# A decoder layer on one core: the preparation of the first token group spread over its head pairs, and its first tokens in two halves

## The chip, the core and the metric

One core of a Trainium2 chip runs the whole kernel. The metric is the device time of one execution in microseconds.

## The reference

A decoder layer over 16 sequences of 128 tokens with 256 channels, in three parts, each followed by an addition and a layer norm: decayed linear attention with 16 heads of 128, a recurrent mixing with a context, and a mixture of 8 experts. What matters here is the first part:

```python
qkv = silu(x @ w_qkv.T)                    # 16 heads, each q, k, v of 128
diag_decay = where(idx >= 0, exp(-s * idx), 0)
o = (q @ k.T * diag_decay) @ v             # block by block, with a carried state
o = norm_w * (o * rsqrt(mean(o * o) + eps))
y = (sigmoid(x @ w_gate.T) * o) @ w_out.T
```

The kernel computes the attention of a whole sequence with one decay matrix of 128 x 128 for each head.

## The kernel before, in words

**Tiling.** The tokens are cut into 4 groups of 4 sequences (512 tokens), and the 16 heads into 8 pairs (`NP`). A pair of a group is one step `it`; the first part is 4 x 8 such steps. All products are made of two parts of each operand, a leading part that is rounded (fp32r) and the rest: lead x lead, lead x rest, rest x lead. So each operand is "split": a cast (the lead) and a subtraction (the rest).

**A pair on TensorE** (`pair`, L985), in this order: `values` of the first two sequences (12 products of 256 columns, L866), `scores` of head 0 (L878), the gate's projection g0 (six products of 512 columns, L854), `outs` of the last pair's head 1 (L901), `values` of the other two sequences, which wait for `val_free`, since both halves use one PSUM bank, the projections k and q of head 1 (qk1), `mixes` of head 0 (L888), the projection g1, `scores` of head 1, the next pair's q and k of head 0 (`first_qk`, L980), `mixes` of head 1, `outs` of head 0. The first pair of a group has two products by zeros (L910) before its first `outs`, and pair 0 of all has no `outs` at its start. The second `first_qk` needs the bank that `tanh_g` of head 1 frees on ScalarE.

**ScalarE** (L1148 to L1262) takes the tanh of each projected bank and the square of the mixed values; **VectorE** (L1372 to L1390) makes of them q, k, v, the masked scores (the scores by `decay`) and the gated values (twice, `gated_full` and its lead); **GpSimd** (L722, L725) adds the squares and makes the rest of the gated values.

**Weights in the first group** (the other groups load split weights that the first one stored). A pair's weights come in five pieces: qk0, g0, v, qk1, g1 (`PIECES`). SyncE loads a piece into `w_stage`; ScalarE casts it (`split_lead`, L1251), GpSimd makes its rest (`split_rest`, L619), TensorE uses it, and SyncE stores both parts to HBM. The output weights wo go the same way, but are first scaled by the norm's weights on VectorE (`scale_wo`, L1550, two SBUF tensors as inputs), then cast (`lead_wo`, L1258) and their rest made (`split_wo`, L626). For the next pair, pieces g0 and v are prepared in the middle of a pair, qk1 and g1 later, qk0 of the pair after at its end. wo of the next pair is scaled right after the first mask, cast after the casts of g0 and v, and its rest made behind theirs.

**Order on each queue.** Every engine runs its list in order. `mixing(place)` marks four places in a pair, 0 to 3, in the lists of TensorE, ScalarE, GpSimd and VectorE. In pair 0 the other work of the beginning sits there: ScalarE makes the 14 decay tiles of heads 2 to 15 in two batches of seven (places 1 and 2, `other_decays`), GpSimd cuts them all at place 2 (`cut_decays`), VectorE splits the tokens of groups 1, 2 and 3 at places 1, 2 and 3 (`split_tokens`, L1582 and L1584), and behind pair 0 it makes the mixing's `step_w` (L1608) and some constants (to L1618). VectorE's pair 0 is behind a wait for all four small constant loads (`const_ld`, 64) and `scale_wo(0, 0)`; ScalarE's is behind the cast of qk0 of pair 1 and `lead_wo(0)`. Pairs 1 to 5 or 6 are hardware loops on all engines.

**SyncE's queue** (L374 to L412): piece qk0, the tokens of group 0 (one load of 512 KB), the slopes, the pieces g0, v, qk1, g1; after the split of qk0 its store, piece qk0 of pair 1, wo of pair 0, four small loads (the norm's weights first, the gate weights last), the tokens of groups 1 to 3. Then for each pair `stores`: a wait for the split of wo, its store, the load of the next wo; then g0, v, qk1, g1, each with a wait for its split, its store and the load of the same piece for the next pair; then qk0 likewise.

## Time and profile before

| | us |
|---|---|
| median of 3 runs | 1028.48 |
| lowest, highest | 1028.25, 1029.58 |
| the profiled execution | 1028.78 |
| its span | 1026.9 |
| TensorE busy | 954.7 (93%) |
| VectorE, ScalarE, GpSimd busy | 679.9, 475.6, 493.5 |
| chain that ended last | PE 77%, DVE 12% |

PE is TensorE's products and PEld its weight loads, DVE is VectorE, ACT ScalarE, POOL GpSimd, SP SyncE with its DMA queue. Times in the rows are microseconds from the span's start. In a timeline each line merges consecutive instructions of one kind; the brackets give the engine's idle time ahead of it and who ended it. PEclk is TensorE's granted clock as a share of 2.4 GHz.

### The profile page before, as it was taken

What the parts mean: (1) busy time and instruction counts of PE and PEld (TensorE: products, weight loads), DVE (VectorE), ACT (ScalarE), POOL (GpSimd) and SP (SyncE); (2) the same over time, 40 slices, a digit from 0 to 9 for tenths busy, and PEclk for the clock granted to TensorE, in tenths of its full rate; (3) what the DMA queues carried; (4) which work ended last, traced back from release to release, by engine and by line L of the source; (5) the groups of instructions that cost most, each with busy time, mean ns of one, the idle gap of its engine ahead of it and who ended that gap; (6) DMA issues with size and microseconds to landing.
All of it is one profiled execution on the core that took longest, in us unless ns stands there. A gap on an engine that the chain in (4) does not pass through costs nothing.

```text
span 1026.9 us, 18556 instructions
## 1 busy us (share of the span) xinstructions
PE 954.7 (93%) x6528; PEld 884.2 (86%) x6528; DVE 679.9 (66%) x1206; ACT 475.6 (46%) x885; POOL 493.5 (48%) x412
## 2 busy tenths in 40 slices
PE   5799999999999999999998998989999999999970
PEld 4699999887998987998987997779999999999970
DVE  3855545769855769755779857875576655556544
ACT  3454543343233343233352335735566665666523
POOL 5676663435423555423656415701546544565463
PEclk9999999999999999999999999999999999999995
DMA  7647676666346464357354344620424333233054
GB/s 241 232 154 247 213 245 225 203 208 210 124 142 207 129 181 154 119 156 269 129 186 131 121 163 139 212 91 1 144 74 140 109 109 120 92 127 110 17 182 165
DMA packets 90509, 159.66 MB, mean 155 GB/s; under 512 B 9246, under 2 KB 41282, under 8 KB 90434
## 3 DMA queue, kind: packets, MB, share of 16 engines
q1 hardware_dynamic: 83842, 138.58, 41.5%
q0 software_dynamic: 6592, 20.08, 5.6%
q8 instruction: 48, 0.79, 0.3%
q14 instruction: 27, 0.22, 0.1%
HBM read 113.91 MB, written 45.76 MB: 155 GB/s over the span
## 4 chain that ended last, share of the span: by engine, by line
PE 77%; DVE 12%; issue 4%; ACT 2%; POOL 2%; DMA 2%; SPq 0%; DVEq 0%; POOLq 0%; ACTq 0%
PE proj_ps L854 19%; PE y_ps L1062 12%; PE val_ps L866 8%; PE proj_ps L1055 8%; PE y_ps L901 7%; PE mixed_ps L888 5%; PE mixed_ps L1055 4%; PE score_ps L1055 4%; PE score_ps L878 4%; PE val_ps L1062 2%; PE turn_ps L915 2%; DVE gated L1390 1%; DVE pre L1425 1%; DVE den L1465 1%; ACT square L1154 1%
## 5 line engine op out<-in xcount | busy, mean ns | idle before, releaser
L854 PE MATMUL proj_ps<-x,w_both 128*128 128x512 f32 x1152 | 295.8, 401 | 11.1 <-DVE x L1584 9.1
L854 PEld LDWEIGHTS proj_ps<-x,w_both 128*128 128x128 f32 x1152 | 209.3, 190 | 49.5 <-DVE x L1584 9.1
L722 POOL TENSOR_TENSOR sq_sum<-sq_sum,square 128x512 f32<-128x512 f32 x64 | 82.9, 1295 | 262.2 <-ACT square L1154 261.5
L1699 DVE TENSOR_TENSOR hid<-full,hid 128x320 fp32r<-128x320 f32 (+1 forms) x160 | 110.4, 703 | 99.2 <-ACT hid L1320 98.4
L1062 PE MATMUL y_ps<-w_p,hid 128*128 128x256 f32 x1152 | 152.4, 284 | 5.6 <-DVE hid L1699 5.6
L1062 PEld LDWEIGHTS y_ps<-w_p,hid 128*128 128x128 f32 x1152 | 147.0, 192 | 9.0 <-issue 4.6
L703 POOL TENSOR_TENSOR w_p<-w_stage,w_p 128x512 fp32r<-128x512 f32 x72 | 102.6, 1436 | 106.7 <-ACT w_p L1193 64.4
L1148 ACT ACTIVATE tanh_qk<-proj_ps 128x512 f32<-128x512 f32 x128 | 76.0, 597 | 107.0 <-PE proj_ps L854 107.0
L866 PE MATMUL val_ps<-w_both,x 128*128 128x256 f32 x768 | 104.3, 285 | 6.8 <-DVE v_sb L1372 6.8
L901 PE MATMUL y_ps<-wo_both,gated 128*128 128x256 f32 (+1 forms) x768 | 106.0, 288 | 3.3 <-POOL gated L725 3.3
L901 PEld LDWEIGHTS y_ps<-wo_both,gated 128*128 128x128 f32 x768 | 98.1, 190 | 8.6 <-POOL gated L725 5.0
L866 PEld LDWEIGHTS val_ps<-w_both,x 128*128 128x128 f32 x768 | 96.7, 191 | 8.3 <-DVE v_sb L1372 8.2
L725 POOL TENSOR_TENSOR gated<-gated_full,gated 128x512 fp32r<-128x512 f32 x64 | 97.1, 1517 | 8.8 <-DVE gated L1390 5.6
L1148 ACT ACTIVATE tanh_v<-val_ps 128x512 f32<-128x512 f32 x64 | 38.3, 598 | 134.9 <-PE val_ps L866 134.9
L1055 PE MATMUL proj_ps<-feed,w_p 128*128 128x320 f32 (+1 forms) x480 | 88.1, 330 | 0.0
L1372 DVE SCALAR_TENSOR_TENSOR v_sb<-tanh_v,val_ps 128x512 f32<-128x512 f32 x64 | 43.6, 681 | 66.7 <-ACT tanh_v L1148 66.2
L888 PEld LDWEIGHTS mixed_ps<-masked,v_sb 128*128 128x128 f32 x512 | 65.8, 191 | 18.2 <-DVE masked L1377 11.8
L1055 PEld LDWEIGHTS proj_ps<-feed,w_p 128*128 128x128 f32 x480 | 74.6, 190 | 3.3
L888 PE MATMUL mixed_ps<-masked,v_sb 128*128 128x128 f32 x512 | 68.8, 277 | 8.7 <-DVE masked L1377 6.3
L1372 DVE SCALAR_TENSOR_TENSOR q_sb<-tanh_qk,proj_ps 128x512 f32<-128x512 f32 x64 | 43.7, 684 | 42.5 <-ACT tanh_qk L1148 41.9
L1148 ACT ACTIVATE tanh_g<-proj_ps 128x512 f32<-128x512 f32 x64 | 38.3, 598 | 71.7 <-PE proj_ps L854 71.7
L878 PE MATMUL score_ps<-q_sb,k_sb 128*128 128x128 f32 x512 | 67.8, 275 | 0.2
(250 smaller groups left out, 1527.5 us busy)
## 6 DMA issues: line engine op xcount, KB each, us to landing
w_both<-w_parts SPq DMA_DIRECT2D x72, 512.0 KB, 4.5
w_stage<-in_w SPq DMA_DIRECT2D x36, 512.0 KB, 4.3
w_parts<-w_both SPq DMA_DIRECT2D x24, 512.0 KB, 4.8
w_both<-w_parts SPq DMA_DIRECT2D x48, 256.0 KB, 3.2
wo_both<-wo_parts SPq DMA_DIRECT2D x24, 512.0 KB, 5.3
w_stage<-in_wp SPq DMA_DIRECT2D x24, 256.0 KB, 4.9
slot_rows<-init_row POOLq DMA_DIRECT2D x8, 650.0 KB, 4.8
rows_in<-slot_rows SPq DMA_DIRECT2D x8, 650.0 KB, 4.2
```

The costliest lines, as they stand in the source:

```text
L703: g_.tensor_tensor(out=parts_[1], in0=whole, in1=parts_[0].bitcast(F32), op=ALU.subtract).then_inc(s[done], 1)
L725: g_.tensor_tensor(out=gated[r][1][:], in0=gated_full[:], in1=gated[r][0][:].bitcast(F32), op=ALU.subtract)\
L854: m = nc.tensor.matmul(proj_ps[bank][:], w_slot[i][:, a:a + HD], x_parts[g][k][:, c, :], start=(n == 0), stop=(n == len(products) - 1))
L866: m = nc.tensor.matmul(val_ps[:, b, :], x_parts[g][k][:, c, t:t + T], w_slot[i][:, a:a + 2 * HD], start=(n == 0), stop=(n == len(products) ...
L878: m = nc.tensor.matmul(score_ps[:, t], k_sb[r][:, t], q_sb[r][:, t], start=True, stop=True)
L888: m = nc.tensor.matmul(mixed_ps[:, t], v_sb[:, b, r * HD:(r + 1) * HD], masked[r][:, t], start=True, stop=True)
L901: m = nc.tensor.matmul(y_ps[:, b, :], gated[r][i][:, b * T:(b + 1) * T], w, start=False, stop=(last and i == 1), skip_group_check=True)
L1055: m = nc.tensor.matmul(to, lhs, feed[at % 2][k][:, c, cols], start=(j == 0), stop=(j == len(products) - 1))
L1062: m = nc.tensor.matmul(accs[j], hid[n % RING][i][:, j * P:(j + 1) * P], w2_p[k][:, f * C:(f + 1) * C], start=False, stop=(f == FC - 1 and ...
L1148: nc.scalar.activation(to, of, ACT.Tanh, scale=0.5).then_inc(s[done], 1)
L1372: v.scalar_tensor_tensor(out=to, in0=r, scalar=1.0, in1=ps, op0=ALU.add, op1=ALU.mult).then_inc(s[done], 1)
L1699: v.tensor_tensor(rest, full[k % 4][:, 0:cols.stop - cols.start], lead.bitcast(F32), ALU.subtract) .then_inc(s["hid_rest"], 1)
```

## The change

The tokens of group 0 are loaded, cast and subtracted in two halves (channels 0 to 127, then 128 to 255); the first half is loaded ahead of weight piece qk0, and the first projection waits for each half where it comes to it. Ahead of the first projection TensorE multiplies zeros 14 times. All steps of wo (SyncE's store and load, the scaling, the cast, the rest) stand at the end of the pair in place of its first half. The decays of a pair's two heads are made and cut during the pair before it. The token splits of groups 1 to 3 go to pairs 1 to 4 (the cast at place 2 of pairs 1, 2, 3, the subtraction at place 0 of pairs 2, 3, 4), `step_w` to pair 5 and the constants to pair 6, each at place 0. The loops over pairs on VectorE, ScalarE and GpSimd are unrolled; those of TensorE and SyncE stay.

```diff
 @@ SyncE
+            def first_tokens(c):
+                sp.dma_start(x_stage[0][:, c * GT:(c + 1) * GT], xT[0][:, c, :]).then_inc(s[f"x0_ld{c}"], 16)
+
+            first_tokens(0)
             piece("qk0", 0)
-            sp.dma_start(x_stage[0][:], xT[0].rearrange("p c t -> p (c t)")).then_inc(s["x0_ld"], 16)
+            first_tokens(1)
...
             def stores(hp, raw, raw_qk0):
 
-                wait_apart(sp, s["wo_split"], hp + 1, s["sp_waits"])
-                store_wo(hp)
-                if raw:
-                    load_wo(hp + 1)
                 for n, name in enumerate(("g0", "v", "qk1", "g1")):
...
                     piece("qk0", hp + 2)
+
+                wait_apart(sp, s["wo_split"], hp + 1, s["sp_waits"])
+                store_wo(hp)
+                if raw:
+                    load_wo(hp + 1)
 @@ GpSimd
-                    if r == 0 and split_out:
+                    if r == 1 and split_out:
                         split_wo(g * NP + hp + 1)
...
-            pair(0, 0, lambda place: cut_decays(3, slice(2, NH)) if place == 2 else None, PIECES, True)
-            with pool.Fori(1, NP - 2) as hp:
-                pair(0, hp, lambda place: None, PIECES, True)
-            pair(0, NP - 2, lambda place: None, ("g0", "v", "qk1", "g1"), True)
-            pair(0, NP - 1, lambda place: None)
+            for hp in range(NP):
+                def next_decays(place):
+                    if place == 1 and hp < NP - 1:
+                        cut_decays(hp + 2, slice(2 * hp + 2, 2 * hp + 4))
+                names = PIECES if hp < NP - 2 else ("g0", "v", "qk1", "g1") if hp < NP - 1 else ()
+                pair(0, hp, next_decays, names, hp < NP - 1)
 @@ TensorE
+                    if halves and (i, k) == (0, 0):
+
+                        pe.wait_ge(s["x_split"], c + 1)
...
-            pe.wait_ge(s["x_split"], 1)
+            pe.wait_ge(s["pool_const"], 2)
+            for _ in range(14):
+                nc.tensor.matmul(score_ps[:], zeros_b[:, 0:P], zeros_b[:], start=True, stop=True)
             first_qk(0, 0, 0, False)
 @@ ScalarE: pair
-                if split:
-                    lead_wo(it + 1)
...
                 squares(it, 1)
                 if "qk0" in split:
                     split_lead("qk0", it + 3)
+                if split:
+                    lead_wo(it + 1)
                 mixing(3)
...
+            for hp in range(NP):
+                def next_decays(place):
+                    if place == 1 and hp < NP - 1:
+                        decays(range(2 * hp + 2, 2 * hp + 4))
 @@ VectorE: pair
-                if split_out:
-                    scale_wo(it + 1, hp + 1)
                 mixing(0)
...
                 gate(it, 1)
+                if split_out:
+                    scale_wo(it + 1, hp + 1)
                 mixing(3)
...
+            for c in range(CC):
+                dve.wait_ge(s[f"x0_ld{c}"], 16)
+                lead_tokens(0, c + 1, slice(c, c + 1))
+                rest_tokens(0, slice(c, c + 1))
...
+            for hp in range(NP):
+                def step(place):
+                    if place == 2 and 1 <= hp < NG:
+                        dve.wait_ge(s["x_ld"], 16 * (NG - 1))
+                        lead_tokens(hp, CC + hp)
+                    if place == 0 and 2 <= hp <= NG:
+                        rest_tokens(hp - 1)
+                    if place == 0 and hp == NG + 1:
+                        steps_of_mixing()
+                    if place == 0 and hp == NG + 2:
+                        constants()
+
+                dve.wait_ge(s["pool_const"], 18 + hp if hp else 16)
+                if hp == NP - 1:
+                    dve.wait_ge(s["x_split"], NG + 1)
+                pair(0, hp, step, split_out=hp < NP - 1)
```

`lead_tokens` and `rest_tokens` are the cast and the subtraction of `split_tokens`; `steps_of_mixing` and `constants` hold what stood behind pair 0 on VectorE.

## Rows read from the trace of the kernel before

**Rows 1.** Windows by stage, all engines: busy us and instructions, PE clock, DMA.
```profile
core 0: us, PE busy (x) PEld busy (x) DVE busy (x) ACT busy (x) POOL busy (x), PEclk, DMA share, GB/s
0.00:60.00 60.00, 42.46 (x242) 36.36 (x243) 35.88 (x51) 27.69 (x58) 39.62 (x52) 0.97 0.61 202
60.00:170.00 110.00, 110.00 (x733) 100.91 (x731) 57.38 (x79) 49.46 (x92) 66.08 (x58) 1.00 0.69 234
```

**Rows 2.** Timeline of PE, pairs 0 and 1: start, us, what [idle before].
```profile
9.07 4.40 PE L854 MATMUL proj_ps<-x,w_both 128*128 128x512 f32 x12 [9.07 <-DVE x L1584]
...
17.44 1.70 PE L866 MATMUL val_ps<-w_both,x 128*128 128x256 f32 x12
...
24.01 1.13 PE L888 MATMUL mixed_ps<-masked,v_sb 128*128 128x128 f32 x8 [2.12 <-issue]
...
30.83 1.66 PE L854 MATMUL proj_ps<-x,w_both 128*128 128x512 f32 x6 [2.03 <-ACT tanh_g L1148]
...
33.21 0.59 PE L910 MATMUL y_ps<-zeros_b 128*128 128x512 bf16 x2
...
35.08 1.60 PE L866 MATMUL val_ps<-w_both,x 128*128 128x256 f32 x12
...
44.95 1.95 PE L866 MATMUL val_ps<-w_both,x 128*128 128x256 f32 x12 [3.65 <-DVE v_sb L1372]
...
59.06 1.60 PE L866 MATMUL val_ps<-w_both,x 128*128 128x256 f32 x12
```

**Rows 3.** Timeline of PE, a steady pair of the first group.
```profile
64.22 1.61 PE L866 MATMUL val_ps<-w_both,x 128*128 128x256 f32 x12
...
68.40 1.05 PE L888 MATMUL mixed_ps<-masked,v_sb 128*128 128x128 f32 x8
...
76.62 1.60 PE L866 MATMUL val_ps<-w_both,x 128*128 128x256 f32 x12
```

**Rows 4.** PE: group 9.0 to 11.8 us; windows: busy, clock, DMA, GB/s.
```profile
L854 PE MATMUL proj_ps<-x,w_both 128*128 128x512 f32 x6 | 2.9, 656 | 9.1 <-DVE x L1584 9.1
...
46.50:47.00 0.50, 0.50 (x3) 0.50 1.19 320
668.00:674.00 6.00, 3.44 (x21) 1.00 0.98 334
674.00:678.00 4.00, 4.00 (x18) 0.57 0.10 39
```

**Rows 5.** Timeline of DVE, start to pair 2.
```profile
7.39 1.63 DVE L1584 TENSOR_TENSOR x<-key,x 128x1024 fp32r<-128x1024 f32 x1
...
14.75 0.68 DVE L1550 SCALAR_TENSOR_TENSOR wo_stage<-wo_stage,norm_sb 128x512 f32<-128x512 f32 x1
...
22.62 0.69 DVE L1550 SCALAR_TENSOR_TENSOR wo_stage<-wo_stage,norm_sb 128x512 f32<-128x512 f32 x1 [4.64 <-DMA wo_stage<-in_wout]
...
38.26 2.19 DVE L1584 TENSOR_TENSOR x<-new_d,x 128x1024 fp32r<-128x1024 f32 x1
...
59.22 0.68 DVE L1390 SCALAR_TENSOR_TENSOR gated<-tanh_g,mixed_ps 128x512 fp32r<-128x512 f32 x1
...
63.39 1.70 DVE L1550 SCALAR_TENSOR_TENSOR wo_stage<-wo_stage,norm_sb 128x512 f32<-128x512 f32 x1 [0.78 <-DMA wo_stage<-in_wout]
```

**Rows 6.** Timeline of SP's queue; then DMA issues: KB each, us to landing.
```profile
10.50 0.43 SPq L406 DMA_DIRECT2D gate_sb<-in_gate_w  x1
...
18.25 0.64 SPq L390 DMA_DIRECT2D wo_parts<-wo_both  x1
...
w_stage<-in_wp SPq DMA_DIRECT2D x10, 256.0 KB, 4.7
...
gate_sb<-in_gate_w SPq DMA_DIRECT2D x1, 8.0 KB, 2.5
```

**Rows 7.** Timeline of ACT: decays; the values' tanh of pair 2.
```profile
28.15 2.15 ACT L1268 ACTIVATE decay<-dist,neg_slope 128x128 f32<-128x128 f32 x7
...
60.70 0.60 ACT L1148 ACTIVATE tanh_v<-val_ps 128x512 f32<-128x512 f32 x1 [1.77 <-PE val_ps L866]
```

**Rows 8.** Timeline of POOL: pieces of pair 0 after the first.
```profile
7.07 5.07 POOL L619 TENSOR_TENSOR w_both<-w_stage,w_both 128x256 fp32r<-128x256 f32 x4 [0.27 <-ACT w_both L1251]
```

More of the change, by code:

```diff
@@ L846, in _, with project @@
             products = [(c, i, k) for c in range(CC) for i, k in ((0, 0), (0, 1), (1, 0))]
-            def project(bank, used, name, g, j=0):
+            def project(bank, used, name, g, j=0, halves=False):
                 pe.wait_ge(s[f"proj{bank}_free"], ONE + used)
@@ L982, in first_qk @@
                     weights("qk0", it, loaded)
-                project(j, 3 * it, "qk0", g, j)
+                project(j, 3 * it, "qk0", g, j, halves=(j == 0 and not loaded and type(it) is int and it == 0))
             def pair(g, hp, last, mixing, first=False, start=False, loaded=True):
@@ L1276, in _ @@
             lead_wo(0, stored=False)
-            def other_decays(place):
-                if place in (1, 2):
-                    middle = NH // 2 + 1
-                    decays(range(2, middle) if place == 1 else range(middle, NH))
-            pair(0, 0, other_decays, PIECES)
-            with act.Fori(1, NP - 2) as hp:
-                pair(0, hp, lambda place: None, PIECES)
-            pair(0, NP - 2, lambda place: None, ("g0", "v", "qk1", "g1"))
-            pair(0, NP - 1, lambda place: None)
+            for hp in range(NP):
+                def next_decays(place):
+                    if place == 1 and hp < NP - 1:
+                        decays(range(2 * hp + 2, 2 * hp + 4))
+                names = PIECES if hp < NP - 2 else ("g0", "v", "qk1", "g1") if hp < NP - 1 else ()
+                pair(0, hp, next_decays, names)
             def group(g, last):
@@ L1577, in _, with lead_tokens, rest_tokens @@
                 dve.sem_inc(s[name], ONE)
-            def split_tokens(g):
-                now = [x[:] for x in x_parts[g]]
+            def lead_tokens(g, n, part=slice(0, CC)):
                 stage = x_stage[g][:].rearrange("p (c t) -> p c t", c=CC)
-                v.tensor_copy(now[0], stage).then_inc(s["x_lead"], 1)
-                dve.wait_ge(s["x_lead"], g + 1)
-                v.tensor_tensor(now[1], stage, now[0].bitcast(F32), ALU.subtract).then_inc(s["x_split"], 1)
-            dve.wait_ge(s["x0_ld"], 16)
-            split_tokens(0)
+                v.tensor_copy(x_parts[g][0][:, part, :], stage[:, part, :]).then_inc(s["x_lead"], 1)
+                dve.wait_ge(s["x_lead"], n)
+            def rest_tokens(g, part=slice(0, CC)):
+                stage = x_stage[g][:].rearrange("p (c t) -> p c t", c=CC)
+                lead, rest = [t[:, part, :] for t in x_parts[g]]
+                v.tensor_tensor(rest, stage[:, part, :], lead.bitcast(F32), ALU.subtract).then_inc(s["x_split"], 1)
+            for c in range(CC):
+                dve.wait_ge(s[f"x0_ld{c}"], 16)
+                lead_tokens(0, c + 1, slice(c, c + 1))
+                rest_tokens(0, slice(c, c + 1))
             dve.wait_ge(s["slope_ld"], 16)
@@ L1596, in _ @@
             scale_wo(0, 0)
-            def other_tokens(place):
-                if place == 1:
-                    dve.wait_ge(s["x_ld"], 16 * (NG - 1))
-                if place:
-                    split_tokens(place)
-            dve.wait_ge(s["pool_const"], 16)
-            assert NG - 1 < PLACES
-            pair(0, 0, other_tokens, split_out=True)
-            step_w4 = step_w[:].rearrange("p (c x) -> p c x", c=CC)
-            link(v.tensor_copy(step_w4, mixw_sb[:].unsqueeze(2).to_broadcast([P, CC, GT])))
@@ L1609, in _ @@
-            v.memset(step_w[:].rearrange("p (s t) -> p s t", t=T)[:, :, 0:1], NEG)
-            for buf in (top, num, den):
-                v.memset(buf[:, 0:1], 0.0)
-            v.tensor_scalar(neg_mixu[:], mixu_sb[:], -1.0, None, ALU.mult)
-            v.memset(seen[:], 0.0)
-            link(v.memset(seen_b[:], 0.0))
-            v.memset(low_sb[LOW:STACK, :].bitcast(F32), 1.0).then_inc(s["low_ready"], 1)
-            v.memset(wu_odd[:], 0.0).then_inc(s["low_ready"], 1)
-            for i in range(2):
-                m = v.tensor_copy(wd_p[i][:].rearrange("p c x -> p (c x)"), zeros_b[:, 0:CC * P])
@@ L1619, in _, with steps_of_mixing, constants @@
-            m.then_inc(s["low_ready"], 1)
+            def steps_of_mixing():
+                link(v.tensor_copy(step_w[:].rearrange("p (c x) -> p c x", c=CC), mixw_sb[:].unsqueeze(2).to_broadcast([P, CC, GT])))
+                v.memset(step_w[:].rearrange("p (s t) -> p s t", t=T)[:, :, 0:1], NEG)
+            def constants():
+                for buf in (top, num, den):
+                    v.memset(buf[:, 0:1], 0.0)
+                v.tensor_scalar(neg_mixu[:], mixu_sb[:], -1.0, None, ALU.mult)
+                v.memset(seen[:], 0.0)
+                link(v.memset(seen_b[:], 0.0))
+                v.memset(low_sb[LOW:STACK, :].bitcast(F32), 1.0).then_inc(s["low_ready"], 1)
+                v.memset(wu_odd[:], 0.0).then_inc(s["low_ready"], 1)
+                for i in range(2):
+                    m = v.tensor_copy(wd_p[i][:].rearrange("p c x -> p (c x)"), zeros_b[:, 0:CC * P])
+                m.then_inc(s["low_ready"], 1)
@@ L1621, in _ @@
             GROUP_LINKS = 30
             start = chain.n
-            dve.wait_ge(s["pool_const"], 19)
-            with dve.Fori(1, NP - 1) as hp:
-                pair(0, hp, lambda place: None, split_out=True)
-            dve.wait_ge(s["x_split"], NG)
-            pair(0, NP - 1, lambda place: None)
             def group(g, last):
```

4 lines of the change are left out of this document (2 added, 2 removed).

## The prediction, made before the changed kernel was run

> **What bounds the kernel now.** First the windows by stage [rows 1]: from 60 to 170 us TensorE is busy all the time at the full clock; from 0 to 60 us it is busy for 42.5 us only, with fewer products. VectorE, ScalarE and GpSimd are far from full in both. So inside the first group the steady pairs are bound by TensorE alone, and only what happens before 60 us can be won there. Then TensorE's timeline. A steady pair is 17.56 us long: the values' products that open the stretches at 59.06 and 76.62 are one pair apart [rows 2, 3]. Pairs 0 and 1 of the first group are not steady [rows 2]: the first product starts at 9.07; before the mixing products at 24.01 there are 2.12 us of idle time, before the second q/k projection at 30.83 2.03 us, before the values at 44.95 3.65 us (the smaller waits are in the sums below). Pair 1 opens at 35.08, pair 2 at 59.06: 23.98 us. The clock costs something too [rows 4]: the first six projections take 656 ns each in the mean and the first twelve 4.40 us [rows 2]; from 46.5 us the granted clock is 0.50, the lower of the two levels (1.2 GHz), after the idle time that ended at 44.95.
>
> Then the timelines of the other engines, to see who makes TensorE wait. **2.12 us:** VectorE scales wo of the next pair at 22.62, after 4.64 us of waiting for its transfer, and the second half of the values is queued behind it [rows 5]. The transfer is late since SyncE, after the gate weights at 10.50 and three token loads, issued nothing more until GpSimd had split wo of pair 0; the store of that is at 18.25 [rows 6]. **2.03 us:** ScalarE makes seven decay tiles (2.15 us at 28.15) ahead of the tanh that frees the second projection bank [rows 7]. **3.65 us:** VectorE is working through the other groups' token splits (2.19 us at 38.26 is the last of three), the mixing's step weights and the constants, and only then reaches the values of pair 1.
>
> **The change, part by part.** Sums are made against the profiled execution (1028.78 us, span 1026.9); the median of the runs is 1028.48, 0.3 less. What a measurement of this kernel can tell from no change is about 0.2%, 2 us.
>
> 1. *Start: tokens in halves, the first ahead of the weights, zeros multiplied.* The first projection now needs half a cast and half a subtraction. The weights' q/k piece is issued one place later, an issue of 0.43 to 0.47 us [rows 6]; its split on GpSimd, which was done before 7.07, where the next piece starts [rows 8], is done at 7.2 to 7.5 now. The second half of the tokens lands about when the whole did, at 6.0, and needs half of a cast and half of the subtraction's 1.63 us (which ended all of it at 9.02 [rows 5]); so it is split at about 7.9, when the three products of the first half are through. TensorE can start at 7.25 in place of 9.07. The zeros need GpSimd's second constant (ready at about 1.6 us). The two zeroing products of the kernel before last 0.59 us together [rows 2] and overlap, so a further one adds 0.25 to 0.3 us; 14 take some 4 us at the upper clock, and 7 at the most at half of it, ending by 8.7. If they raise the clock, twelve projections take 2.9 us in place of 4.40: the values begin at about 10.0; if they don't, at about 13.0, as before.
>
> Here page and row differ. The rows grant 1.00 from the beginning, and by that number there is nothing to warm; the durations are those of the lower level [rows 4]. The Trainium skill ("TensorE: Matmul & The Clock Gate", Part 1) has the lower level as the default of an engine that was idle, and by it the start would gain 1.5 us from the zeros, by the granted clock none. My sum needs neither, for this reason: the second half of the values (17.44 before) waits for VectorE's first half, that for ScalarE's tanh, that for wo of pair 0, and wo is scaled behind a wait for all four small constant loads. The last, the gate weights, is issued at 10.50 and lands 2.5 us later [rows 6], at 13.0, so before it was not felt at 14.75 [rows 5]. It moves 0.4 us back with the rest of the queue, to 13.4. From the scaling to the second values it was 17.44 - 14.75 = 2.69 us, so these now start at 16.1: **-1.3 us**, with about 1.9 us of idle TensorE ahead of them. Bounds: 0, if the constants come a further 1.3 us late; -3.3, if they don't hold it and the whole start gets through. I take the middle since the landing has its own row. The values' weights are no new wait: GpSimd's four other pieces took 5.07 us from 7.07 in the order g, v, qk, g [rows 8], so v is ready at about 10.
>
> 2. *wo at the end of the pair; its load last in SyncE's queue.* The wait for wo's load leaves VectorE's pair 0. From the second values to the mixing products it was 24.01 - 17.44 = 6.57 us [rows 2], in a steady pair 68.40 - 64.22 = 4.18 [rows 3]: **-2.4 us**. SyncE no longer waits for wo's split ahead of the pieces of pair 1; their stores and loads go out from about 12.8 us on (three token loads behind 10.9, 0.5 us each), 0.64 us for a store and 0.43 for a load [rows 6] and the waits between them, say 1.5 us for both: the v piece at about 15.2. A 256 KB piece lands 4.7 us after issue [rows 6], at about 20; ScalarE casts it at about 22.3, ahead of the tanh that TensorE needs by 24.9. It is covered by some 2 us. On ScalarE, VectorE and GpSimd alike the moved wo steps now come last in the pair. That makes a chain across the pair's end: the gate's last operation (59.22 to 59.90), the scaling, which takes 1.70 us beside a busy GpSimd [rows 5], the cast 0.6, then the next values' tanh at about 62.1 in place of 60.70 [rows 7], VectorE's first values until 63.4. The second values of TensorE start at 64.22 [rows 3]: 0.8 us are left, so I cost it at nothing. GpSimd's split of wo ends some 2 us before it is next wanted; the load of wo, issued about 7 us into a pair, is wanted about 18 us into it.
>
> On the contention: the scaling reads two SBUF tensors and took 1.70 us at 63.39, beside GpSimd's splits [rows 5]. The Trainium skill ("GPSIMD Engine Reference", Key points) says that GpSimd contends with VectorE instructions that have two SBUF inputs. Priced as at 22.62, with GpSimd idle (0.69), the chain would have 1.8 us of slack and the sum would be the same.
>
> 3. *Decays two heads at a time.* In pair 0 ScalarE has two tiles (2/7 of 2.15, 0.6 us) where it had seven. From the mixing products to the next pair it was 35.08 - 24.01 = 11.07 us [rows 2]; steady it is 76.62 - 68.40 = 8.22 [rows 3], and pair 0 has the two zeroing products more, 0.25: **-2.6 us**. In later pairs the 0.6 us take the place of the wo cast that left this point. GpSimd cuts 0.4 us a pair in place of 1.8 once, in slack.
>
> 4. *Token splits, step weights and constants spread over pairs 1 to 6.* Pair 1 goes from 23.98 to 17.56 us, with the 3.65 us, the waits before it and the fall of the clock: **-6.4 us**. The 2.2 us of a subtraction (and the 2 us of the constants) now lie between the first mask and the second values of a pair: the mask ends at about 64.0 in the worst order, and the second values are ready at 66.5 (their products start at 64.22 and last 1.61 [rows 3], the tanh 0.60 [rows 7]), so 2.4 us are free; the cast lies between second mask and q, 1.2 us free and 3 us more before q is wanted. If that cover went, each would cost 1 us or less, four to six times.
>
> 5. *Loops unrolled on three engines.* TensorE shows no gap at the loops' ends, so no gain. More instructions are fetched; pair 0 was unrolled and shows no idle time put down to issue on VectorE or ScalarE. Nothing, at worst 1 us in all.
>
> Sum: 1.3 + 2.4 + 2.6 + 6.4 = 12.7 us. What follows the first group waits for work, not for a time, and moves up as it is: 1028.78 - 12.7 = 1016.1, by the median 1015.8. I say **1016.0 us**.
>
> **The rivals.**
> - *The clock falls in the remaining idle time.* The 2.12 and 2.03 us of idle time before 24.01 and 30.83 did not lower it, but in the window 668 to 674, with TensorE busy for 3.44 us of 6, it fell and the next window has 0.57 [rows 4]. Twelve projections at the lower level were 1.4 us longer, the values before them 0.3. So 1017.7. Any later wait can flip in the same way, in both directions.
> - *Transfers of pair 1 are late.* The pieces now go out right behind three 512 KB token loads. Were the v piece as late as 24 to 25 us, the tanh behind it would hold TensorE for 1 to 3 us: 1017 to 1019. Against it: the kernel before loads 1.5 MB in about 5 us here.
> - *The whole start gets through*, the constants being no bound: 2.0 us more, 1014.0.
> - *Slower: the chain across the pair's end.* ScalarE waits for wo's scaling with the next pair's tanh queued behind it, in pairs 0 to 6. It decides once it grows by over 0.8 us; beyond that every us costs 7. The 12.7 us are gone at 1.8 us a pair, that is, at a chain longer by 2.6 us: 1029 at that point, 1032 at 3.0. It would need wo's load some 9 us late, or a scaling of over 4 us; no row shows either.
> - *The steps don't act as stated*, the first pairs being held by something that I don't see: gain 4 us or less, 1024 to 1028.
>
> **How the numbers follow.** Forecast 0.58, clock fall 0.12, late transfers 0.11, whole start 0.12, slower 0.03, hardly any effect 0.04. The range takes in the first four with the bounds of part 1 and one turn of the clock either way: 12.7 - 1.3 - 1.7 - 1.7 = 8.0 gives 1020.5; 12.7 + 2.0 + 1.7 = 16.4 gives 1012.3. Faster by over 0.2% 0.95, within 0.2% 0.02, slower by over 0.2% 0.03.
>
> **What would show it.** In the changed kernel's timeline: second values of pair 0 at about 16.1 and behind ScalarE; mixing products 4.2 us later; pair 1 opening at about 28.9 and pair 2 at 46.4; each later pair 17.56 us; tanh of the values 3 us after a pair's opening. It is wrong if pairs 1 to 7 are longer than 17.6 us (part 2 or 4), if pair 0 takes over 13.5 us from its second values to pair 1 (part 2 or 3), or if the groups behind change in length.

## The result, and the profile after

The median went from 1028.37 us (4 runs, 1028.06 to 1029.58) to **1016.71 us** (4 runs, 1015.74 to 1018.9). The ratio is 0.9887 with a 95% interval of 0.9872 to 0.9903, so 10 to 13 us less. The profiled execution is the slowest of the four: 1018.9 us, span 1017.0, against a span of 1026.9 before, 9.9 less; the others are 2.1 to 3.2 us faster. What a profile can say of that difference stands with the experiments.

The windows by stage (busy us and instructions of PE, PEld, DVE, ACT and POOL, then clock, DMA share, GB/s), against [rows 1]:

```profile
0.00:49.00 49.00, 44.07 (x250) 36.26 (x251) 24.52 (x35) 24.36 (x47) 31.74 (x52) 0.97 0.77 255
49.00:160.00 111.00, 111.00 (x741) 101.92 (x740) 65.59 (x98) 53.12 (x103) 76.49 (x64) 1.00 0.70 230
```

Both tables are cut near the opening of pair 2 (59.06 us before, 48.82 now). TensorE is busy in the first stretch for 44.1 us of 49. VectorE has lost 11.4 us of work there, and has 8.2 us more in the stretch behind, where TensorE stays full.

The timeline of TensorE (PE) in the changed kernel, against [rows 2, 3]:

```profile
1.68 4.51 PE L1030 MATMUL score_ps<-zeros_b 128*128 128x512 bf16 x14 [1.68 <-POOL zeros_b L603]
7.21 3.34 PE L863 MATMUL proj_ps<-x,w_both 128*128 128x512 f32 x12 [1.01 <-POOL w_both L624]
10.38 1.59 PE L875 MATMUL val_ps<-w_both,x 128*128 128x256 f32 x12
...
16.69 1.89 PE L875 MATMUL val_ps<-w_both,x 128*128 128x256 f32 x12 [2.17 <-DVE v_sb L1380]
18.38 4.35 PE L863 MATMUL proj_ps<-x,w_both 128*128 128x512 f32 x12
22.57 1.05 PE L897 MATMUL mixed_ps<-masked,v_sb 128*128 128x128 f32 x8
...
31.26 1.60 PE L875 MATMUL val_ps<-w_both,x 128*128 128x256 f32 x12
...
36.42 1.61 PE L875 MATMUL val_ps<-w_both,x 128*128 128x256 f32 x12
...
48.82 1.60 PE L875 MATMUL val_ps<-w_both,x 128*128 128x256 f32 x12
```

The zeros run from 1.68; the projections start at 7.21 (9.07 before) and take 3.34 us (4.40 before), pair 0 opens at 10.38. Its second values, at 16.69 (17.44 before), wait 2.17 us. Pair 1 opens at 31.26 (35.08) and pair 2 at 48.82 (59.06): pair 1 is 17.56 us long, and so are pairs 2 to 7 behind it. At pair 2's opening 10.24 us are won; at the opening of the last pair of the first part it is 10.21 (605.17 and 594.96 us), over the whole span 9.9. So nothing of it is given back group by group.

One row is too long: the twelve projections at 18.38 take 4.35 us. TensorE's windows (busy, clock, DMA share, GB/s) tell why; the clock is at its lower level (1.2 GHz, half of the upper one) from about 18 to 21, after the 2.17 us of waiting:

```profile
16.50:18.00 1.50, 1.31 (x11) 1.00 0.90 293
18.00:20.00 2.00, 2.00 (x8) 0.51 1.06 396
20.00:22.00 2.00, 2.00 (x7) 0.64 1.05 408
22.00:24.00 2.00, 2.00 (x15) 1.00 1.07 391
```

VectorE (DVE) and ScalarE (ACT) at the same places, against [rows 5, 7]. VectorE:

```profile
13.35 1.35 DVE L1558 SCALAR_TENSOR_TENSOR wo_stage<-wo_stage,norm_sb 128x512 f32<-128x512 f32 x1 [1.45 <-DMA gate_sb<-in_gate_w]
15.95 0.69 DVE L1380 SCALAR_TENSOR_TENSOR v_sb<-tanh_v,val_ps 128x512 f32<-128x512 f32 x1 [1.25 <-ACT tanh_v L1159]
...
44.56 1.08 DVE L1588 CAST x<-keep_e 128x1024 fp32r<-128x1024 f32 x1
...
48.82 0.68 DVE L1398 SCALAR_TENSOR_TENSOR gated<-tanh_g,mixed_ps 128x512 fp32r<-128x512 f32 x1
49.42 0.89 DVE L1558 SCALAR_TENSOR_TENSOR wo_stage<-wo_stage,norm_sb 128x512 f32<-128x512 f32 x1
51.56 0.69 DVE L1380 SCALAR_TENSOR_TENSOR v_sb<-tanh_v,val_ps 128x512 f32<-128x512 f32 x1 [1.26 <-ACT tanh_v L1159]
```

The wait ahead of 13.35 is for the gate weights' transfer, as forecast, and the scaling takes 1.35 us there, for 0.68 at 14.75 in the kernel before. In the rows the difference is who began first. GpSimd's operation beside it, before and then now:

```profile
14.80 1.78 POOL L619 TENSOR_TENSOR w_both<-w_stage,w_both 128x512 fp32r<-128x512 f32 x1 [1.80 <-ACT w_both L1251]
```

```profile
12.86 1.29 POOL L624 TENSOR_TENSOR w_both<-w_stage,w_both 128x512 fp32r<-128x512 f32 x1
```

Before, VectorE began 0.05 us ahead, the scaling took 0.68 us and GpSimd's operation 0.5 us more than its 1.29. Now GpSimd is ahead, and the scaling ends at 14.70, 0.55 us after GpSimd's operation (14.15). At 44.56 a cast of tokens lies in a gap. At 49.42 the scaling at the pair's end takes 0.89 us, and the next pair's first values end at 52.25, 1.7 us before TensorE's second values would start (53.98). ScalarE:

```profile
24.15 0.92 ACT L1262 CAST w_both<-w_stage 128x256 fp32r<-128x256 f32 x2
24.97 0.69 ACT L1279 ACTIVATE decay<-dist,neg_slope 128x128 f32<-128x128 f32 x2
25.56 0.58 ACT L1159 ACTIVATE tanh_g<-proj_ps 128x512 f32<-128x512 f32 x1
...
50.34 0.62 ACT L1269 CAST wo_both<-wo_stage 128x512 fp32r<-128x512 f32 x1 [1.65 <-DVE wo_stage L1558]
50.87 0.59 ACT L1159 ACTIVATE tanh_v<-val_ps 128x512 f32<-128x512 f32 x1
```

Pieces g0 and v of pair 1 are cast at 24.15 with no wait for a transfer, two decay tiles follow, and the tanh that frees the bank starts at 25.56. At 50.34 wo's cast holds up the values' tanh (50.87) a little.

### The profile page after: what moved, and what is told of

The parts are those of the page before. It is cut to its first block, busy times and chain, and to the rows that moved or that the text cites. A ratio compares the mean times of both kernels' runs of the same rounds, so it can differ in the third digit from the quotient of the medians.

```text
span 1017.0 us, 18387 instructions
## 1 busy us (share of the span) xinstructions
PE 957.2 (94%) x6542; PEld 884.9 (87%) x6542; DVE 677.3 (67%) x1208; ACT 475.7 (47%) x885; POOL 494.8 (49%) x418
## 4 chain that ended last, share of the span: by engine, by line
PE 77%; DVE 12%; issue 4%; DMA 2%; POOL 2%; ACT 2%; SPq 1%; DVEq 0%; POOLq 0%; ACTq 0%
PE proj_ps L863 20%; PE y_ps L1073 11%; PE val_ps L875 9%; PE y_ps L910 8%; PE proj_ps L1066 7%; PE mixed_ps L897 6%; PE score_ps L887 4%; PE mixed_ps L1066 4%; PE score_ps L1066 4%; PE val_ps L1073 2%; PE turn_ps L924 2%; DVE pre L1433 1%; DVE gated L1398 1%; DVE den L1473 1%; DMA keep_e<-expert_out 1%
## 5 line engine op out<-in xcount | busy, mean ns | idle before, releaser
L730 POOL TENSOR_TENSOR gated<-gated_full,gated 128x512 fp32r<-128x512 f32 x64 | 99.4, 1552 | 7.7 <-DVE gated L1398 5.0
L897 PEld LDWEIGHTS mixed_ps<-masked,v_sb 128*128 128x128 f32 x512 | 65.9, 191 | 15.7 <-DVE masked L1385 11.8
```

What stands on the lines that cost most here:

```text
L730: g_.tensor_tensor(out=gated[r][1][:], in0=gated_full[:], in1=gated[r][0][:].bitcast(F32), op=ALU.subtract)\
L897: m = nc.tensor.matmul(mixed_ps[:, t], v_sb[:, b, r * HD:(r + 1) * HD], masked[r][:, t], start=True, stop=True)
```

## The experiments

In the table below a stretch of the first two pairs is the difference of two starts in TensorE's timeline of each kernel's profiled execution: A, second values of pair 0; B, from there to the mixing products; C, from there to pair 1; D, pair 1; end, where pair 2 opens. The median is of that kernel's runs, the ratio is to the kernel before on the same chip, whose median was 1029.59 beside the four "no zeros" to "tokens back", 1027.99 beside "norm early" to "loops written out alone" and 1028.29 beside the last three; so ratios compare better than medians. "Low" is where the granted clock was at the lower level before pair 2.

| kernel | A | B | C | D | end | low | median | ratio (95%) |
|---|---|---|---|---|---|---|---|---|
| before | 17.44 | 6.57 | 11.07 | 23.98 | 59.06 | in D | 1028.37 | |
| changed | 16.69 | 5.88 | 8.69 | 17.56 | 48.82 | in B | 1016.71 | 0.9887 (0.9872, 0.9903) |
| no zeros | 16.76 | 4.29 | 8.65 | 17.56 | 47.26 | none | 1014.86 | 0.9860 (0.9834, 0.9886) |
| wo back | 16.28 | 6.33 | 10.37 | 17.56 | 50.54 | in C | 1020.58 | 0.9911 (0.9889, 0.9933) |
| decays back | 16.44 | 4.29 | 9.33 | 17.57 | 47.63 | none | 1018.90 | 0.9902 (0.9880, 0.9925) |
| tokens back | 16.72 | 4.28 | 9.55 | 26.14 | 56.69 | in D | 1026.97 | 0.9981 (0.9966, 0.9995) |
| norm early | 15.03 | 4.29 | 8.65 | 17.56 | 45.53 | none | 1016.09 | 0.9877 (0.9862, 0.9892) |
| clock held | 16.71 | 4.28 | 8.65 | 17.56 | 47.20 | none | 1015.79 | 0.9884 (0.9869, 0.9899) |
| both | 14.97 | 4.36 | 8.65 | 17.56 | 45.54 | none | 1015.93 | 0.9878 (0.9863, 0.9893) |
| loops written out alone | 17.60 | 6.63 | 10.10 | 23.34 | 57.67 | in D | 1028.85 | 1.0003 (0.9990, 1.0016) |
| tokens alone | 17.49 | 6.65 | 10.31 | 17.56 | 52.01 | none | 1023.32 | 0.9952 (0.9939, 0.9965) |
| wo alone | 17.31 | 4.28 | 9.53 | 25.80 | 56.92 | in D | 1026.93 | 0.9984 (0.9973, 0.9996) |
| decays alone | 18.16 | 6.64 | 9.64 | 23.98 | 58.42 | in D | 1027.23 | 0.9990 (0.9981, 0.9999) |

Against the changed kernel only "tokens back", "loops written out alone" and the three parts alone have an interval that is clear of its own. So in the whole time the runs show the worth of the token splits; that of the start, wo and the decays is read from the timelines.

**The changed kernel without the zeros.**

```diff
             pe.wait_ge(s["pool_const"], 2)
-            for _ in range(14):
-                nc.tensor.matmul(score_ps[:], zeros_b[:, 0:P], zeros_b[:], start=True, stop=True)
             first_qk(0, 0, 0, False)
```

> The changed kernel without the 14 products by zeros; all else stays. My theory: the start is not on the path, since the second half of pair 0's values (16.69 us in the changed kernel) waits for wo of pair 0 and thereby for the gate weights. The first twelve projections take 4.3 to 4.4 us in place of 3.34, the first values begin at 11.5 to 12.5 in place of 10.38, the second values stay at 16.1 to 17.0, and the time stays within 1.5 us of the changed kernel's (1016.7), 1015 to 1018. With less idle time before the second values the clock may not fall there, which would take up to 1.7 us off. Rival (the earlier start is worth its time in full): second values 1.2 to 1.9 us later and 1018 to 1019.

TensorE's timeline:

```profile
7.35 5.46 PE L863 MATMUL proj_ps<-x,w_both 128*128 128x512 f32 x12 [7.35 <-POOL w_both L624]
12.61 1.95 PE L875 MATMUL val_ps<-w_both,x 128*128 128x256 f32 x12
...
16.76 1.70 PE L875 MATMUL val_ps<-w_both,x 128*128 128x256 f32 x12
```

The first projections take 5.46 us, a good 1 us more than I had expected, and pair 0 opens at 12.61, 2.2 us later than in the changed kernel; the second values are where they were (16.76 and 16.69). The zeros do what they say and are worth nothing: what they win is waited away. Here TensorE is never idle ahead of the second values, and the clock didn't fall. The median is not above the changed kernel's; the intervals of the ratios overlap, so that it is faster is not shown.

**wo back in the first half of the pair.**

```diff
 @@ SyncE, stores
+                wait_apart(sp, s["wo_split"], hp + 1, s["sp_waits"])
+                store_wo(hp)
+                if raw:
+                    load_wo(hp + 1)
                 for n, name in enumerate(("g0", "v", "qk1", "g1")):
 @@ VectorE, pair (ScalarE and GpSimd likewise)
                 mask(it, hp, 0)
+                if split_out:
+                    scale_wo(it + 1, hp + 1)
```

> The changed kernel with all steps of wo back where they were (scaling after the first mask, cast and rest in the first half of the pair, SyncE's store and load of wo ahead of the pieces). My theory: in pair 0 the second values of VectorE wait again for wo's load, so from TensorE's second values to its mixing products 6 to 7 us in place of 4.2 (5.88 with the clock fall in the profiled run): 2 to 3 us more, 1018.5 to 1021; later pairs stay at 17.56. If it was rather the store and load order that mattered, the pieces of pair 1 are late as well and pair 0 grows by over 4 us. Rival (moving wo was worth nothing, the rest of the change covers it): 1016 to 1017.

B is 6.33 in place of 4.28, 2.1 us more, within the expected 2 to 3. C is 10.37 in place of 8.65, 1.7 more, and 1.6 of that is the clock: at its lower level six projections take 2.65 us for 1.63 and eight products of scores 1.67 for 1.05, with no idle time of TensorE between them. D is unharmed.

**All decays back in pair 0.**

```diff
 @@ ScalarE
-                    if place == 1 and hp < NP - 1:
-                        decays(range(2 * hp + 2, 2 * hp + 4))
+                    middle = NH // 2 + 1
+                    if place in (1, 2) and hp == 0:
+                        decays(range(2, middle) if place == 1 else range(middle, NH))
 @@ GpSimd
-                    if place == 1 and hp < NP - 1:
-                        cut_decays(hp + 2, slice(2 * hp + 2, 2 * hp + 4))
+                    if place == 2 and hp == 0:
+                        cut_decays(3, slice(2, NH))
```

> The changed kernel with the 14 decay tiles of heads 2 to 15 back in pair 0 (seven at place 1, seven at place 2, one cut of all). My theory: the tanh that frees the second projection bank comes 1.5 us later, and the second batch delays the next q and k; from pair 0's mixing products to pair 1 10.5 to 11.1 us in place of 8.7, that is 1.8 to 2.4 us more: 1018 to 1019.5. Rival (these tiles were late only because of the weight casts ahead of them waiting for a transfer): under 1 us more, 1016.5 to 1017.5.

ScalarE's timeline:

```profile
22.31 0.92 ACT L1262 CAST w_both<-w_stage 128x256 fp32r<-128x256 f32 x2
23.12 2.15 ACT L1279 ACTIVATE decay<-dist,neg_slope 128x128 f32<-128x128 f32 x7
25.18 0.57 ACT L1159 ACTIVATE tanh_g<-proj_ps 128x512 f32<-128x512 f32 x1
```

The seven tiles are back ahead of the tanh, but the casts in front of them no longer wait for a transfer, so the tanh comes at 25.18 where TensorE wants the bank at 25.4: 0.39 us of idle time where it was 2.03. C is 0.68 longer, not 1.8 to 2.4. The profile fits the rival. The ratio is 0.0015 above the changed kernel's (1.5 us), and the intervals overlap. Its profiled execution takes 2.5 us more than the one with the clock held, below. Pair 2 opens only 0.4 us later; the other 2.0 are behind the first part (422.5 us for 420.4 from the last pair's opening), where this execution has two stretches at the lower clock and the other none.

**The token splits, step weights and constants back in and behind pair 0.**

```diff
 @@ VectorE
-                    if place == 2 and 1 <= hp < NG:
-                        dve.wait_ge(s["x_ld"], 16 * (NG - 1))
-                        lead_tokens(hp, CC + hp)
-                    if place == 0 and 2 <= hp <= NG:
-                        rest_tokens(hp - 1)
...
+                    if place and hp == 0:
+                        if place == 1:
+                            dve.wait_ge(s["x_ld"], 16 * (NG - 1))
+                        lead_tokens(place, CC + place)
+                        rest_tokens(place)
...
                 pair(0, hp, step, split_out=hp < NP - 1)
+                if hp == 0:
+                    steps_of_mixing()
+                    constants()
```

> The changed kernel with the token splits of groups 1 to 3 back at places 1 to 3 of pair 0, and the step weights and constants behind pair 0. My theory: this was the largest part, 3.65 us of waiting before pair 1's second values and the fall of the clock behind it; pair 1 at 22 to 24 us in place of 17.56: 1021 to 1023.5. Rival (before it was late only together with the decays and wo): pair 1 at 18 to 20 us, 1017.5 to 1019.

VectorE's timeline, then TensorE's:

```profile
32.77 0.68 DVE L1558 SCALAR_TENSOR_TENSOR wo_stage<-wo_stage,norm_sb 128x512 f32<-128x512 f32 x1
...
35.19 2.19 DVE L1594 TENSOR_TENSOR x<-new_d,x 128x1024 fp32r<-128x1024 f32 x1
...
41.12 0.67 DVE L1380 SCALAR_TENSOR_TENSOR v_sb<-tanh_v,val_ps 128x512 f32<-128x512 f32 x1
```

```profile
41.85 2.93 PE L875 MATMUL val_ps<-w_both,x 128*128 128x256 f32 x12 [5.33 <-DVE v_sb L1380]
```

D is 26.14 us, and most of the whole gain is gone (0.9981, a median of 1026.97 where I expected 1021 to 1023.5). The loss is larger, since the rest of the work has moved up: TensorE reaches the wait earlier (5.33 us idle in place of 3.65), while VectorE ends its list at 41.1, and the clock is down where TensorE goes on (twelve products of values in 2.93 us for 1.60).

**The clock held by products in the idle time.**

```diff
                 mixing(0)
+                if start:
+                    for _ in range(8):
+                        nc.tensor.matmul(mixed_ps[:], zeros_b[:, 0:P], zeros_b[:], start=True, stop=True)
                 values(it, g, 1)
```

> The changed kernel with 8 products by zeros (512 columns each, into the bank of the mixing products, which is free then) ahead of pair 0's second values, in TensorE's idle time of 2.17 us. My theory: the clock stays at the upper level; the twelve projections behind the second values take 2.9 us in place of 4.35, the profiled execution gains 1.5 to 1.8 us on the changed kernel's profiled one (1018.9), and the runs spread less: 1015 to 1016.5. Rival (the clock fell for another reason, or the zeros themselves delay the values): no gain, 1016.5 to 1018.

TensorE's timeline:

```profile
14.38 1.90 PE L1010 MATMUL mixed_ps<-zeros_b 128*128 128x512 bf16 x8
16.71 1.69 PE L875 MATMUL val_ps<-w_both,x 128*128 128x256 f32 x12 [0.42 <-DVE v_sb L1383]
18.24 2.91 PE L863 MATMUL proj_ps<-x,w_both 128*128 128x512 f32 x12
20.99 1.05 PE L897 MATMUL mixed_ps<-masked,v_sb 128*128 128x128 f32 x8
```

The second values start where they did, and the projections behind them take 2.91 us in place of 4.35: B is 4.28, 1.6 less, and pair 2 opens 1.62 us earlier. The size of the clock's fall is shown by that; that the products prevented it is not, as with tokens or decays back the clock stayed up over the same wait of 2.15 and 2.16 us. The profiled execution is 1015.73, 3.2 less than the changed kernel's. The other 1.5 us are behind the first part: from the last pair's opening to the end it is 422.0 us in the changed kernel and 420.4 here. The same place in the experts' stage, as a window and the timeline behind TensorE's wait of 1.80 us, the changed kernel's and then this one's:

```profile
676.00:684.00 8.00, 6.20 (x29) 0.79 0.00 1
681.37 2.67 PE L1066 MATMUL score_ps<-feed,w_p 128*128 128x512 f32 x6
```

```profile
672.00:680.00 8.00, 6.20 (x44) 1.00 0.00 0
679.22 1.63 PE L1069 MATMUL score_ps<-feed,w_p 128*128 128x512 f32 x6
```

TensorE is busy for as long in both windows, but gets through 29 products in one and 44 in the other, and the six products of the same step take 2.67 and 1.63 us. The wait ahead of them is 1.80 us in both; the clock is not the same (0.79 and 1.00).

**The norm's weights and wo of pair 0 early.**

```diff
             for name in ("g0", "v", "qk1", "g1"):
                 piece(name, 0)
+            load_wo(0)
+            sp.dma_start(norm_sb[:], norm_w).then_inc(s["norm_ld"], 16)
...
-            dve.wait_ge(s["const_ld"], 16 * 4)
+            dve.wait_ge(s["norm_ld"], 16)
             scale_wo(0, 0)
```

> The changed kernel with wo of pair 0 and the norm's weights loaded right behind the first five weight pieces, and VectorE waiting for the norm's weights alone ahead of the scaling. My theory: the wait for the gate weights was what held the second values of pair 0; scaling at 12 to 12.5 us in place of 13.35, second values at 15.0 to 15.6 in place of 16.69, no or less fall of the clock: 1014 to 1016. Rival (something else, as GpSimd's work or the cast of the next q/k piece, holds it): second values later than 16.2, time as the changed kernel's, 1016 to 1017.5.

TensorE's timeline:

```profile
15.03 1.70 PE L876 MATMUL val_ps<-w_both,x 128*128 128x256 f32 x12
...
19.32 1.05 PE L898 MATMUL mixed_ps<-masked,v_sb 128*128 128x128 f32 x8
```

The second values start at 15.03 with no wait worth a bracket, B is 4.29 and pair 2 opens at 45.53, 3.3 us before the changed kernel's. So the wait for the constants and for wo of pair 0 was what held the start. The edit moves both loads, and how much is due to each can be read from the changed kernel's transfers:

```profile
wo_stage<-in_wout SPq DMA_DIRECT2D x1, 256.0 KB, 4.1
```

That load was issued at 8.52, so wo landed at about 12.6, 0.7 us before the gate weights. The wait for four constants alone would have given 0.7 us at the most; here the scaling starts 1.1 us earlier, at 12.21, and takes 0.82 us for 1.35. The runs (1015.53 to 1016.49) don't show all of it: this profiled execution has two stretches at the lower clock in the experts' stage, and its last part takes 422.9 us. Whether the zeros of the start are worth something here, where TensorE no longer waits ahead of the second values, was not run.

**Both together.** The edit is the last two, with 4 products in place of 8.

> Both: wo of pair 0 and the norm's weights early, and 4 products by zeros in what is left of the idle time. If the two are independent: second values at 15.0 to 15.6 us and the clock at the upper level from there on: 1013.5 to 1015, faster than each alone. If the first alone already keeps the clock up: as the first alone.

Pair 2 opens at 45.54 (second values at 14.97): as with the norm early alone, which kept the clock up by itself. The median is 1015.93. By their intervals none of the three can be told from the changed kernel.

**The loops written out, alone, in the kernel before.** The three `Fori` over pairs 1 to 5 or 6 are Python loops.

> The kernel before with its three loops over the pairs of the first group (VectorE, ScalarE, GpSimd) written out, and nothing else. My theory: nothing, 1027.5 to 1029, steady pairs at 17.56 us. Rival (the loops' ends cost time that TensorE's timeline doesn't show, or fetching more instructions costs): over 1 us to either side.

The ratio is 1.0003 (0.9990, 1.0016): nothing. Its stretches C and D are 1.0 and 0.6 shorter than before in this execution all the same, which says how far such stretches differ from one execution to another when several waits and the clock meet there.

**One part alone in the kernel before: tokens, wo, decays.** The edits are those of the change; tokens and decays need the loops written out.

> The kernel before with the token splits, step weights and constants spread over pairs 1 to 6 as in the change (VectorE's loop written out for it), all else as before. Theory A (the parts add up as my prediction had it): pair 1 at 17.56 to 18.5 us, pair 0 unchanged at about 21.8: 1021 to 1023. Theory B, formed after the undo runs (VectorE's list was one block of 13 us behind which the rest was hidden; once it is gone only wo's wait and the late tanh are left): 7 to 9 us less, pair 0 at 19.5 to 21 us, 1019.5 to 1021.5.

> The kernel before with only the steps of wo moved to the end of the pair. Theory A (the parts add up): 2 to 2.4 us less, 1026 to 1026.5. Theory B: the 2.1 us won ahead of the mixing products of pair 0 are lost again in pair 1, since the scaling and the cast of wo now wait behind the token splits, and the next tanh behind them: pair 0 2 to 3 us shorter, pair 1 as long as before or longer (24 to 27), 1026.5 to 1029.

> The kernel before with only the decays made two heads at a time in the pair before (loops written out for it). Theory A (the parts add up): 2.6 us less, 1025.5 to 1026.5. Theory B: the tanh ahead of the second projection comes 1.5 us earlier, but VectorE's token splits still hold pair 1: pair 0 about 1 to 1.5 us shorter, pair 1 as much longer, the whole within 0.7 us of the kernel before.

Tokens alone bring D from 23.98 to 17.56 and leave B as it was: 3.6 to 6.3 us less by the interval. wo alone takes 2.3 us from B and 1.5 from C, and D grows by 1.8: 0.4 to 2.8 us less by the interval. TensorE's timeline shows where it comes back, at 42.87:

```profile
17.31 1.69 PE L867 MATMUL val_ps<-w_both,x 128*128 128x256 f32 x12
...
21.59 1.05 PE L889 MATMUL mixed_ps<-masked,v_sb 128*128 128x128 f32 x8
...
42.87 2.93 PE L867 MATMUL val_ps<-w_both,x 128*128 128x256 f32 x12 [5.32 <-DVE v_sb L1373]
```

The outcome is nearer to theory B, but its chain is not what the trace shows. VectorE does the scaling at 33.35, ahead of the last token split, and makes the values of pair 1 at 42.14 straight behind its list, without waiting for a tanh. Pair 1 opens 4.0 us earlier than before and VectorE's list ends only 2.1 us earlier, so TensorE waits for the same block again. Decays alone leave D at 23.98. B and D are worth the same alone and together.

C is harder to divide. It is 11.07 in the kernel before, but 10.10 and 10.31 in two kernels that leave its work alone (loops, tokens); wo alone has 9.53, decays alone 9.64, and both together 8.65 to 8.69. wo's cast and the decay tiles stand ahead of the same tanh, and moving one of them alone takes 0.5 to 1.5 us off by this, depending on what one compares with.

The start was not run alone, and the halves of the first tokens were not taken back. The second values of pair 0 start at 16.28 to 16.76 us in the seven kernels with the new start and the old wait for the constants (the longer chain below has 16.70), and at 17.31 to 18.16 in the five with the old start.

**The chain across the pair's end, made longer.**

```diff
                 dve.wait_ge(s["w_wo"], 16 * n + 16)
+                if n:
+                    for t in range(4):
+                        v.scalar_tensor_tensor(out=diff[...], in0=wo_stage[:], scalar=0.5,
+                                               in1=norm_sb[...], op0=ALU.mult, op1=ALU.mult)
                 v.scalar_tensor_tensor(out=wo_stage[:], ...
```

> The changed kernel with four more operations of the scaling's kind on VectorE (into unused tiles) ahead of the scaling of wo at the end of pairs 0 to 6, so the chain gate, scaling, cast, tanh, values is 2.4 us longer (4 x 0.60) if they run alone and up to 6.8 (4 x 1.7) beside GpSimd. Theory: the slack in the changed kernel's steady pairs is 1.7 us (first values of VectorE end at 52.25, second values of TensorE start at 53.98), so each of the 7 pairs grows by 0.7 us or more: 1021.5 to 1030, pairs of 18.2 to 19.5 us. Rival (the chain isn't what a pair waits for, or VectorE has more room): pairs at 17.56, 1016.5 to 1018.

The median is 1061.97, ratio 1.0323 (1.0307, 1.0339), far above the expected 1021.5 to 1030, and pairs 1 to 7 take 23.1 to 24.7 us. VectorE's timeline at one pair's end, then TensorE's:

```profile
102.88 0.68 DVE L1398 SCALAR_TENSOR_TENSOR gated<-tanh_g,mixed_ps 128x512 fp32r<-128x512 f32 x1
103.47 2.57 DVE L1560 SCALAR_TENSOR_TENSOR diff<-wo_stage,norm_sb 128x512 f32<-128x512 f32 x2
105.97 2.92 DVE L1560 SCALAR_TENSOR_TENSOR num<-wo_stage,norm_sb 128x512 f32<-128x512 f32 x2
108.81 1.75 DVE L1564 SCALAR_TENSOR_TENSOR wo_stage<-wo_stage,norm_sb 128x512 f32<-128x512 f32 x1
111.80 0.69 DVE L1380 SCALAR_TENSOR_TENSOR v_sb<-tanh_v,val_ps 128x512 f32<-128x512 f32 x1 [1.25 <-ACT tanh_v L1159]
```

```profile
102.88 1.60 PE L875 MATMUL val_ps<-w_both,x 128*128 128x256 f32 x12
...
112.55 2.35 PE L875 MATMUL val_ps<-w_both,x 128*128 128x256 f32 x12 [4.35 <-DVE v_sb L1380]
```

The four operations and the scaling end 6.2 us later after the gate than in the changed kernel (103.47 to 110.56, against 49.42 to 50.31), and TensorE is idle for 4.35 us. Its second values start 9.67 us after the pair's opening (102.88 to 112.55) in place of 5.16 (48.82 to 53.98), 4.5 us later. So 1.7 us were slack, as read from the changed kernel's trace. The rest of the 5.5 to 7.1 us by which a pair grew is the clock, which fell in every pair. The four operations took 1.3 to 1.5 us each beside GpSimd, not 0.60.

## Why the prediction was right in its sum, and where it was not

The forecast was 1016.0 with 12.7 us less; 11.7 us less were measured by the medians, 9.9 by the profiled executions. (The range's lower end should be 1012.1 by its own terms, 1028.48 - 16.4, and not 1012.3.) That the median came within 0.7 us of the forecast says little of the single terms, as the four executions lie 3.2 us apart.

- **The bound.** Right: only pairs 0 and 1 had something to give, pairs 2 to 7 are 17.56 us before and after, and all behind the first group moved up unchanged.
- **Part 1, start.** The reason holds: a transfer held the second values, and without the zeros these are as early. The size was off: 0.75 us for 1.3, since the scaling took 1.35 us and not the 0.68 of 14.75 [rows 5], with GpSimd ahead of it where it had been behind. The reading that the first projections ran at the lower level in spite of a granted clock of 1.00 in the rows is borne out: 5.46 us without the zeros and 3.34 with them, not the 2.9 of the sum. The range's upper bound, the whole start getting through, didn't come and wasn't there to be had: wo of pair 0 landed at about 12.6, and with 2.69 us from the scaling on the second values could not start before 15.3, which is 2.1 us less and not 3.3 (an estimate from these two rows).
- **Part 2, wo.** B fell by 2.3 us (6.57 to 4.28) where the clock stayed up; 2.4 were forecast. The slack of the new chain is 1.7 us, not 0.8, because the scaling takes 0.89 us there and not 1.70. The Trainium skill ("GPSIMD Engine Reference", Key points) says that GpSimd contends with VectorE instructions that have two SBUF inputs. The traces agree: the scaling took anything from 0.68 to 1.75 us. They also show what sets the size: where GpSimd's operation was under way, the scaling ended 0.55 us after it (at 13.35, 49.42 and, in the kernel before, 63.39), so it costs what is left of that operation and 0.55 us. Priced alone it is too cheap; priced at the worst row it was too dear in this place.
- **Part 3, decays.** C fell by 2.4 us (2.6 forecast), but the step put all of it down to the decays, and that failed: bringing all of them back costs 0.68 us of C. The sum came out all the same, by luck as far as the cause goes: the step took the whole difference to a steady pair for itself. The casts of g0 and v, which in the kernel before waited 1.03 us for piece v, and wo's cast stood ahead of the tanh as well as the tiles, and wo's move takes wo's cast away and, since SyncE no longer waits for wo's split ahead of the pieces, the wait for piece v too. About 1 us of the 11.07 before also comes and goes without any change of this work (10.10 and 10.31 above).
- **Part 4, tokens.** 6.42 us of D, as forecast, alone and together with the rest. Without it the other parts are worth almost nothing (0.9981).
- **Part 5, loops.** Nothing, as forecast.
- **The clock, a rival with 0.12.** It came true in the profiled execution, at 1.6 us for a forecast 1.7, over a wait of the length that I had called harmless. It explains 1.6 of the 2.8 us between the forecast and that execution; part 1 was 0.6 short, parts 2 and 3 were 0.1 and 0.2 short, and 0.3 us are in the stages behind.
- **Late transfers.** They didn't come: the v piece of pair 1 was cast at 24.15 with no wait for it.
- **The slower rival.** Its place was the right one to watch: with 6.2 us on the chain every pair paid, 45 us in all. Its point was not 0.8 but 1.7 us, and its price of 7 us for each us beyond was too low: 4.5 us beyond are 32 us by it, and the rest is the clock, which falls in each of the waits. The changed kernel keeps 1.7 us clear of it.

## What to carry to other kernels

Work that is needed only later but stands in a block on one in-order engine is paid by everything behind it: spread it over the gaps of later steps, and price each gap against the next wanted result. When several parts of a change act on the same wait, name the stretch and not the part that gets the gain; undoing one part tells less or more than it is worth alone. A start that is made faster is worth nothing until the next thing that everybody waits for has moved too, and that can be a small constant, with the next transfer close behind it.

## What the runs showed that I had not expected

- The same idle time of 2.15 to 2.17 us ahead of pair 0's second values was followed by a fall of TensorE's granted clock in the changed kernel, and by none with decays or tokens back. In the experts' stage, which no variant touches, the profiled executions have no, one or two stretches at the lower level, and their last part (from the last pair's opening) takes 420.4 (clock held), 421.7 (without the zeros) to 422.0 (changed) and 422.9 us (norm early). These 2.5 us are nearly as much as the better starts bring, which may be why kernels whose pair 2 opens 3.3 us apart can't be told apart by 4 runs; only one execution of each kernel was profiled.
- Of the 3.8 us that moving wo alone took from stretches B and C of pair 0, 1.8 came back one pair later, in the wait for VectorE's block of token splits.
- An operation of VectorE with two SBUF inputs and one of GpSimd did not slow each other evenly: the one that began first kept its length (0.68 or 1.29 us), and the other ended about 0.5 us after it.
